# Per-batch normalisation inside the latent attention, and a threshold search of two bits per step

**Trace summary.** One profiled execution on the slowest core, in us unless ns is written; L12 is line 12 of the kernel. 1 busy time (PEld: TensorE's weight loads), 2 busy tenths in 40 slices (PEclk: granted clock), 3 DMA queues, 4 the chain that ended last, 5 costly groups with the idle time before them and its releaser, 6 DMA issues. The chain is left out here.

```text
span 2885.7 us, 39492 instructions
## 1 busy us (share of the span) xinstructions
PE 2283.3 (79%) x13142; PEld 1653.5 (57%) x13143; DVE 1914.4 (66%) x3472; ACT 1191.4 (41%) x2857; POOL 402.1 (14%) x399
## 2 busy tenths in 40 slices
PE   3899999999999997388599799994056888632697
PEld 2555555555555554277488799993044444331576
DVE  5788888887878875865633455555557888776333
ACT  2445444444444442321022455551046777530132
POOL 0000000000000000200072322203530000032243
PEclk9999999999999998698799899997567999865699
DMA  3466666676666766300000544422433221141132
GB/s 130 102 150 152 155 155 148 148 170 138 154 151 143 155 144 134 102 0 0 0 1 2 142 134 126 131 90 75 104 125 67 45 42 24 51 143 40 51 95 60
DMA packets 129676, 287.17 MB, mean 100 GB/s; under 512 B 28408, under 2 KB 63723, under 8 KB 129020
## 3 DMA queue, kind: packets, MB, share of 16 engines
q1 hardware_dynamic: 111335, 240.51, 34.4%
q0 software_dynamic: 16464, 44.18, 6.0%
q10 hardware_dynamic: 1733, 0.64, 0.1%
HBM read 90.00 MB, written 39.19 MB: 45 GB/s over the span
## 5 line engine op out<-in xcount | busy, mean ns | idle before, releaser
L503 ACT ACTIVATE probs<-tile,neg_max 128x1178 f32<-128x1178 f32 x256 | 318.6, 1244 | 487.2 <-DVE neg_max L551 487.2
L551 DVE TENSOR_REDUCE neg_max<-tile 128x1 f32<-128x1178 f32 x256 | 351.6, 1374 | 157.0 <-PE tile L365 156.8
L405 PE MATMUL out_acc<-probsT,v_pair 128*64 128x256 f32 (+1 forms) x2560 | 385.6, 401 | 29.2 <-DMA probsT<-probs_blocks 29.2
L560 DVE STREAM_TRANSPOSE probs_blocks<-probs 128x1152 f32<-128x1152 f32 x256 | 342.1, 1336 | 0.0
L364 PE MATMUL tile<-k_high_low,q_high_twice 128*128 128x512 f32 (+1 forms) x768 | 291.5, 380 | 9.0 <-ACT probs L503 6.7
L365 PE MATMUL tile<-k_high_low,q_low 128*128 128x512 f32 (+1 forms) x768 | 252.0, 358 | 0.0
L405 PEld LDWEIGHTS out_acc<-probsT,v_pair 128*64 128x64 f32 (+1 forms) x2560 | 142.6, 136 | 165.5 <-issue 86.3
L364 PEld LDWEIGHTS tile<-k_high_low,q_high_twice 128*128 128x128 f32 x768 | 145.6, 190 | 128.2 <-issue 99.8
L1881 ACT ACTIVATE c_exps<-c_s,c_neg_max 128x154 f32<-128x154 f32 x512 | 192.7, 407 | 19.9 <-DVE c_neg_max L1928 18.2
L365 PEld LDWEIGHTS tile<-k_high_low,q_low 128*128 128x128 f32 x768 | 147.1, 192 | 23.6 <-issue 0.2
L1047 PE MATMUL ex_h<-ex_x_hi,ex_w_hi 128*128 128x384 f32 (+1 forms) x512 | 159.5, 311 | 1.0 <-DVE ex_x_lo L1391 1.0
(11 more groups left out here) (419 smaller groups left out, 5524.9 us busy)
## 6 DMA issues: line engine op xcount, KB each, us to landing
probsT<-probs_blocks SPq DMA_DIRECT2D x768, 144.0 KB, 3.7
probsT<-probs_blocks SPq DMA_DIRECT2D x256, 160.0 KB, 3.0
ex_stage<-in_L_ffn_ew SPq DMA_DIRECT2D x48, 512.0 KB, 3.8
y_rows<-ex_y POOLq DMA_DIRECT2D x16, 640.0 KB, 3.2
q_stack<-q_hi SPq DMA_DIRECT2D x16, 512.0 KB, 8.4
w_stage<-in_L_ffn_W SPq DMA_DIRECT2D x16, 512.0 KB, 3.9
x_sb<-in_x SPq DMA_DIRECT2D x4, 1024.0 KB, 12.4
xn_rows<-ln_rows SPq DMA_DIRECT2D x8, 512.0 KB, 2.8
```

Source lines behind the costliest of these rows:

```text
L405: ins = pe.matmul(outp[h * DH:(h + 1) * DH, 0:256], v[0:rows(c), (t // 4) % 2, c, h * DH:(h + 1) * DH], pT[0:rows(c), t % 2, :, c, 2 * h:2 ...
L503: act.activation(probs[:, n % PROBS, 0:KEYS], tile[(5 * t + j) % 2][:, 0:KEYS], ACT.Exp, bias=neg_max[:, t % 2, j:j + 1], accum_out=sums[: ...
L551: dve.tensor_reduce(neg_max[:, t % 2, j:j + 1], tile[(5 * t + j) % 2][:, 0:KEYS], AX.X, ALU.max, negate=True).then_inc(maxed, 1)
L560: dve.transpose(pb[:, t % 2, :, 0:KC - 1, j, :].rearrange("p b c r -> p c b r"), probs[:, n % PROBS, 0:(KC - 1) * P].rearrange("p (c b r) ...
```

**Old kernel.**

- median of three runs: 2887.2 us (2886.8 to 2894.88)
- profiled execution, its span: 2887.37 us, 2885.7 us
- busy over the span: PE 79%, DVE 66%, ACT 41%, POOL 14%
- first product of the attention starts: 62.40 us
- window 80 to 330 us: PE 232.25 busy of 250, DVE 201.10, granted clock 0.97
- window 605 to 880 us: PE 266.19 busy of 275, DVE 224.64, granted clock 1.00
- search, first to last instruction: 2558.33 to 2653.12 us
- in it, window 2558.3 to 2621.3 (weights being split): DVE 45.99 busy of 63, POOL 37.76 in 16 instructions
- in it, window 2621.3 to 2653.2: DVE 17.52 busy of 31.9, POOL 0

**Task.**

```python
def layernorm(x, w, b):                      # of the attention
    mu = jnp.mean(x, axis=-1, keepdims=True); var = jnp.var(x, axis=-1, keepdims=True)
    return (x - mu) * jax.lax.rsqrt(var + EPS) * w + b
# latents: x, 4 x 1024 x 256, normalised once before; contexts: ctx_1024, 4 x 154 x 256
xn, ln = layernorm(ctx, ln_m_w, ln_m_b), layernorm(_layernorm(x), ln_l_w, ln_l_b)
q = ln @ Wq                                  # 8 heads of 64
k, v = jnp.split(jnp.concatenate([xn, ln], axis=-2) @ Wkv, 2, axis=-1)
x = x + (softmax(q k^T * 64 ** -0.5) v) @ Wout
...
pT = softmax(xt @ Wg).T                      # last layer: 8 experts x 4096 tokens
_, top_idx = jax.lax.top_k(pT, 512)          # the 512 best tokens of each expert
```

**Modification.**

`embed` is gone. `latent_attention` loads batch 0 and the weights of queries, keys and values first, then the other three batches and `Wout`. Batch 0 is normalised, turned and copied before the slots; DVE then takes the statistics of the other three, ahead of its part in the first queries, keys and values. Behind slot 0 come the inverses and the context rows of batches 1 to 3. The latents of each later batch are done in six units in six slots (batch 1 in slots 2 to 7, batch 2 in 14 to 19, batch 3 in 30 to 35): DVE scales two or three row tiles for every second slot into unused blocks of `probs_blocks`, PE turns half of them at the end of each slot into `misc`, ACT copies, and the next use of `misc` waits for that copy. Only the contexts of batches 2 and 3 go through DRAM. The last layer's search takes two bits per step: three candidates are compared, counted and summed together, 15 steps, written out without a loop.

```diff
-def embed(nc, io, x_sb, ident, kv2, kv_late, w_q, w_kv, w_out, att_loaded):
...
+def latent_attention(nc, io, x_sb, ident, kv2, w_q, w_kv, w_out, kv_ctx):
+    CT = TB + 2
+    GROUPS = ((0, 3), (3, 6), (6, TB))
+    LATER = {1: 2, 2: 14, 3: 30}
...
+        def later_unit(t):
+
+            for b, t0 in LATER.items():
+                if t0 <= t < t0 + 6:
+                    return b, (t - t0) // 2, (t - t0) % 2
+            return None
+
+        def row_block(b, j):
+
+            if b == 0:
+                return first_rows[:, j]
+            return pb[:, :, 1 + j % 3, KC - 1].rearrange("p k j r -> p k (j r)")
...
+                load_x(0)
+                sp.dma_start(w_q[:, :, :], io["L0_xattn_Wq"].rearrange("(k p) n -> p k n", p=P)).then_inc(w_loaded, 16)
+                sp.dma_start(w_kv[:, :, :], io["L0_xattn_Wkv"].rearrange("(k p) n -> p k n", p=P)).then_inc(w_loaded, 16)
+                for b in range(1, B):
+                    load_x(b)
+                sp.dma_start(w_out[:, :, :], io["L0_xattn_Wout"].rearrange("(q p) n -> p q n", p=P)).then_inc(w_loaded, 16)
                 for t in range(SLOTS):
-                    if t in (16, 32):
-                        b = t // 16 + 1
-                        sp.wait_ge(v_made, (t // 4) * 2)
-                        sp.wait_ge(q_made, t // 2)
-                        sp.dma_start(kv2[:, b % 2, :, :], kv_late[b - 2].rearrange("p (k n) -> p k n", k=KD)).then_inc(kv_loaded, 16)
+                    if t == 1:
+                        sp.wait_ge(ctx_kept, 4)
+                        sp.dma_start(kv_ctx.rearrange("p (b k n) -> p b k n", b=2, k=KD), ctx_late).then_inc(ctx_stored, 16)
+                        sp.wait_ge(ctx_stored, 16)
+                    if t in (LATER[2], LATER[3]):
+                        b = later_unit(t)[0]
+                        sp.wait_ge(v_made, (b - 1) * 8)
+                        sp.wait_ge(q_made, (b - 1) * 8)
+                        sp.dma_start(kv2[:, b % 2, :, N:KEYS], kv_ctx[:, (b - 2) * KD * S:(b - 1) * KD * S].rearrange("p (k n) -> p k n", k=KD)).then_inc(ctx_back, 16)
...
+                def turn_rows(b, g, k, dst):
+                    for j in range(*GROUPS[g]):
+                        o = (j - GROUPS[g][0]) * P
+                        ins = pe.transpose(dst[:, o:o + P], row_block(b, j)[:, k], ident[:, :])
+                    ins.then_inc(rows_turned, 1)
+
+                def turn_ctx(rows_of, dst):
+                    for k in range(KD):
+                        pe.transpose(dst[:, k * 256:k * 256 + P], rows_of[:, 0, k], ident[:, :])
+                        ins = pe.transpose(dst[:, k * 256 + P:k * 256 + S], rows_of[0:S1, 1, k], ident[0:S1, 0:S1])
+                    ins.then_inc(ctx_turned, 1)
...
                 def spread_recip(t):
                     pe.wait_ge(inverted, t + 1)
                     wait(pe, y_added, t)
+                    if later_unit(t + 2) is not None:
+                        b, g, k = later_unit(t + 2)
+                        pe.wait_ge(kv_done, b * 6 + 2 * g + k + 1)
+                    elif t == 0:
+                        pe.wait_ge(ctx_kept, 4)
...
+                pe.wait_ge(identity_made, 2)
+                for g in range(3):
+                    pe.wait_ge(rows_ready, g + 1)
+                    for k in range(KD):
+                        turn_rows(0, g, k, tile[(2 * g + k) // 3][:, (2 * g + k) % 3 * 512:(2 * g + k) % 3 * 512 + 512])
+                pe.wait_ge(ctx_ready, 1)
+                turn_ctx(first_rows[:, TB:CT], misc)
                 pe.wait_ge(w_loaded, 48)
+                pe.wait_ge(kv_done, 6)
+                pe.wait_ge(ctx_kept, 1)
...
+                            if t in (12, 28, 44):
+                                pe.wait_ge(kv_done, (t - 12) // 16 * 6 + 12)
+                                wait(pe, ctx_back, (t - 12) // 16 * 16)
...
+                    if later_unit(t) is not None:
+                        b, g, k = later_unit(t)
+                        pe.wait_ge(rows_ready, b * 3 + g + 1)
+                        wait(pe, y_added, t - 2)
+                        turn_rows(b, g, k, misc)
+                    if t == 0:
+                        pe.wait_ge(ctx_ready, 4)
+                        turn_ctx(ctx_rows[:, 0], misc)
+                        turn_ctx(ctx_rows[:, 1], outp)
+                        pe.wait_ge(ctx_kept, 2)
+                        turn_ctx(ctx_rows[:, 2], misc)
...
+                def keep_rows(b, g, k, src):
+                    act.wait_ge(rows_turned, b * 6 + 2 * g + k + 1)
+                    if b >= 2:
+                        act.wait_ge(v_made, (b - 1) * 8)
+                        act.wait_ge(q_made, (b - 1) * 8)
+                    a, n = GROUPS[g][0] * P, (GROUPS[g][1] - GROUPS[g][0]) * P
+                    act.activation(kv2[:, b % 2, k, a:a + n], src[:, 0:n], ACT.Identity,
+                                   bias=lw[:, 1, k:k + 1], scale=lw[:, 0, k:k + 1]).then_inc(kv_done, 1)
+
+                def keep_ctx(b, src):
+                    act.wait_ge(ctx_turned, b + 1)
+                    for k in range(KD):
+                        dst = kv2[:, b, k, N:KEYS] if b < 2 else ctx_late[:, b - 2, k, :]
+                        ins = act.activation(dst, src[:, k * 256:k * 256 + S], ACT.Identity,
+                                             bias=mw[:, 1, k:k + 1], scale=mw[:, 0, k:k + 1])
+                    ins.then_inc(ctx_kept, 1)
...
+                    if later_unit(t) is not None:
+                        keep_rows(*later_unit(t), misc)
+                    if t == 0:
+                        roots(2)
+                        roots(3)
+                        for b in range(1, B):
+                            keep_ctx(b, outp if b == 2 else misc)
...
+                def normal_rows(b, g):
+                    for j in range(*GROUPS[g]):
+                        ins = normal(row_block(b, j), x_sb[:, b * TB + j, :].rearrange("p (k c) -> p k c", k=KD), P, b * CT + j)
+                    ins.then_inc(rows_ready, 1)
+
+                def normal_ctx(b):
+                    for u, r in ((0, P), (1, S1)):
+                        out = first_rows[0:r, TB + u] if b == 0 else ctx_rows[0:r, b - 1, u]
+                        ins = normal(out, ctx_all[0:r, u, b, :].rearrange("p (k c) -> p k c", k=KD), r, b * CT + TB + u)
+                    ins.then_inc(ctx_ready, 1)
...
+                statistics(0)
+                inverses(0, 1, 0)
+                for g in range(3):
+                    normal_rows(0, g)
+                normal_ctx(0)
+                for b in range(1, B):
+                    statistics(b)
...
+                        if j == 0 and later_unit(t) is not None and later_unit(t)[2] == 0:
+                            b, g, _ = later_unit(t)
+                            dve.wait_ge(rows_turned, b * 6 + 2 * g)
+                            normal_rows(b, g)
...
+                    if t == 0:
+                        inverses(1, B, 2)
+                        for b in range(1, B):
+                            normal_ctx(b)
...
+class PairThreshold:
...
+                    pairs = bits[:, 2:32].rearrange("p (s h) -> p h s", h=2)
+                    step.done(dve.memset(self.thr[:, :], 0))
+                    step.done(dve.tensor_copy(above[:, 0, :], pairs[:, 1, :]))
+                    step.done(dve.tensor_copy(above[:, 1, :], pairs[:, 0, :]))
+                    step.then(dve.tensor_tensor(above[:, 2, :], pairs[:, 0, :], pairs[:, 1, :], ALU.bitwise_or))
+                    for i in range(15):
+                        step.then(dve.tensor_tensor(cand[:, :, :], self.thr[:, :].rearrange("p (c e) -> p c e", c=1).broadcast_to([P, 3, E]),
+                                                    above[:, :, i:i + 1].broadcast_to([P, 3, E]), ALU.bitwise_xor))
+                        for c in range(3):
+                            ins = dve.tensor_tensor(hit[:, c], self.key[:, :, :], self.spread(cand[:, c, :].bitcast(F32)), ALU.is_ge)
+                            step.done(ins)
+                        step.wait()
+                        step.done(dve.tensor_reduce(part[:, :, :], hit[:, :, :, :], AX.X, ALU.add))
+                        dve.wait_ge(self.totalled, i + 1)
+                        step.then(dve.scalar_tensor_tensor(out=kept[:, :, :], in0=tot[:, 0:3 * E].rearrange("p (c e) -> p c e", c=3),
+                                                           scalar=self.cap - 0.5,
+                                                           in1=above[:, 0:1, i:i + 1].broadcast_to([P, 3, E]), op0=ALU.is_ge, op1=ALU.mult))
+                        with nc.allow_low_precision(reason="a sum of at most three equal powers of two, exact as an integer"):
+                            step.then(dve.tensor_reduce(change[:, :], kept[:, :, :].rearrange("p c e -> p e c"), AX.X, ALU.add))
+                        step.then(dve.tensor_tensor(self.thr[:, :], self.thr[:, :], change[:, :], ALU.bitwise_xor))
+
```

(190 more changed lines are left out.)

**Forecast.** DVE and loads were taken to bound the start, PE the attention after it; 15 us net from the normalisation and 19 us from the search gave 2887 - 15 - 19 = 2853 us, 8 times in 10 between 2834 and 2873.

**After the run.** The kernel now needs 1.4% less time.

The changed kernel takes 2847.32 us (median of four runs, 2841.16 to 2853.03) against 2888.36 us before (four runs), a ratio of 0.9857 with a 95% interval of 0.9843 to 0.987: 41 us faster. The profiled execution took 2853.03 us, its span is 2851.3 us; the two profiled executions differ by 34.3 us.

A forecast was written before the change was run, and what follows sets the result against it.

The forecast's parts named there:

- The signs: Whole kernel: faster by over 0.3% at 0.92, within 0.3% at 0.05, slower by over 0.3% at 0.03.
- The earlier start: Before the attention: DVE's first key-copy split begins near 31 us instead of 66.8, 36 us gained.
- The work behind slot 0: Behind slot 0: DVE's 30 inverses and three contexts' rows, about 9 us, then PE's turning; 11 us given back.
- The units in the slots: Attention slots: 48 row transposes cost PE about 6 us, late row normalising and copy waits about 4 us.
- the 4 us allowed for late rows on DVE and for waits: In the slots: late row normalising on DVE and waits for the copies cost about 4 us.
- the net of the normalisation: Start and attention together: 36 us gained less what is given back leaves 15 us gained.
- The search: Last layer's search: 76 us instead of 94.8, above the 63 us the weights need; 19 us gained.
- free step: Search: a pair step without holds takes about 3.65 us, 55 in all, against 2.47 us per old step.
- the holds: Search: POOL's sixteen weight splits stay and draw out DVE's instructions by some 21 us.
- The way to the other side: Units hold PE 2 us each (36 us), slot 0 costs 15, holds eat search's gain: about 2902 us; slower: 0.03.

**Why the prediction was nearly right, and which terms were mis-sized.**

The main cause of the 41 us is two separate gains: the slots of the attention start 38 us earlier and give back about half of that, and the search settles its 30 bits in 15 rounds without a loop. Making the search settle two bits per step, written out, in the kernel before takes it from 2886.34 to 2862.72 us (23.6 us); moving the normalisation alone makes it 2869.2 us (17.1 us). Together they give 40.7 us. The forecast was 34 us (15 from the normalisation, 19 from the search), with 2853 us for a measured 2847.32. The signs and the two gains held; the path of the first gain was read wrongly in part, and four sizes were off.

- **The earlier start** was put at 36 us, by way of DVE: only the statistics of the other three batches would still stand ahead of its first split of a key copy, which was forecast near 31 us and came at 29.72 instead of 66.81, 37.1 us earlier. But that split did not set the start in the trace: from the first product at 24.20 us PE was busy for 13.39 of the 13.40 us to the first scores, so the statistics ran beside its products. The gain is that of the first product, 62.40 to 24.20 us, and the first scores moved by the same 38.2 us (75.83 to 37.67). That the way through DVE gave nearly the same number is partly luck. Nor did DVE and loads alone set the time before: there DVE sat idle for 3.29, 3.17 and 3.17 us until PE had turned a batch's rows, and PE for 6.34 us ahead of the first product, until the block of the normalisation, with its store of the late batches, had ended.
- **The work behind slot 0** was put at 11 us and was too small: DVE's inverses and rows at about 9 us, which was right (55.27 to 63.62, 8.35 us), and the rest of the 11 us for PE's turning, which took 3.83 us (63.67 to 67.50). That DVE has its part in the next keys to finish first, so that it comes to this work only 3.2 us after PE's last product, was put at nothing. PE stands idle for 11.64 us there, and is busy for 5.86 of 17.5 us at a granted clock of 0.70. With that work left out, slot 1 starts 14.2 us earlier, the first write into x comes 11.9 us earlier and the last 12 to 15 us. By the first write 15.0 of the 38.2 us are gone; the 3 us beyond the 11.9 are lost without that work too.
- **The units in the slots** were put at 10 us and cost 2.5 to 5.4, by what is lost from the first write into x to the last in four traces of kernels that hold them (5.4 in the changed kernel, 3.7 and 4.2 with one bit per step, looped and written out, about 2.5 without the work behind slot 0). A unit's transposes take little (three in 0.30 us before the next scores issue, in a window with a granted clock of 1.00), and the copy, 0.67 us, runs beside those scores, so the 4 us allowed for late rows on DVE and for waits were too much. No run left the units out, so their price is read from these shifts alone. The two terms that were given back, 11 and 10 us, were off in opposite directions, and that the net of the normalisation, 15 us for a measured 17.1, came out close is partly luck.
- **The search** was put at 76 us and took 73.7. Its free step was forecast at 3.65 us and is 3.65 us. The mis-sized term is the holds, the time by which POOL's splitting of the weights draws DVE's instructions out: 21 us were carried over from the old loop, 18.5 were seen, and 14.6 both with the search changed alone and without the work behind slot 0. Each pair step has 2.1 us without a tensor_tensor on DVE, in which a split of 2.34 us on POOL can pass nearly free: all 16 splits drew an instruction out in the old search, 13, 11 and 11 in these three.
- **What pays in the search** was not told apart by the forecast. With one bit per step written out, the search takes 87.7 us instead of 94.4 and the kernel 2862.09 us instead of 2869.2: writing out is worth 7 us, most of it 0.33 us that DVE stands idle at the loop's end (17 times in the old search, 5.6 us); halving the rounds is worth the other 14.

The way to the other side, in which every unit holds PE for a round of turn and copy and the holds eat the search's gain, did not come: units cost 0.1 to 0.3 us each on average (2.5 to 5.4 us over 18), not 2.

**What to carry to other kernels.**

Work that a pipeline needs late should not stand in front of its first stage, but moving it is only free where another engine's work covers it: in the tail of a full slot two or three transposes and their copy cost 0.1 to 0.3 us, behind the first slot, where nothing runs beside it, the same kind of work costs its whole chain, here 14 us. In a serial search count the free step, and beside it the loop's end and the other engines' holds; in the old search these were 0.3 us of a free step of 2.5 us, and 0.7 us per step on average. Check a milestone at each stage, since the profiled pair moved by 4.3 us in a stage that the change doesn't touch.

**What the runs showed of the hardware.**

While POOL subtracts 128 x 1024 elements in 2.34 us, a tensor_tensor on DVE can last up to 2.61 us instead of 0.42, but the long reductions of the new search never exceeded 0.953 us (those of the old one 0.421) and the scalar_tensor_tensor that reads PSUM never 0.183, also where they ran wholly within a split; after POOL's last split no instruction is stretched. In all six traces every instruction of the search that lasts over 0.05 us longer than the shortest of its kind and line is a tensor_tensor that overlaps a split. So the hold goes by the kind of DVE instruction, and the sum of holds by how the two engines' periods fall together: summed over the stretched instructions, beyond their usual duration, 23.0 and 22.7 us with thirty looped steps, 22.6 with thirty written out, 18.6, 14.8 and 14.8 with the same fifteen pair steps in three kernels. That POOL's reads are the cause was read from the coincidence in time; no run took POOL's work away.

The Trainium skill, "SBUF — State Buffer", section "Who interferes with whom", says that a DVE instruction with two SBUF inputs contends with a GpSimd instruction that reads SBUF, and that a tensor_reduce on trn2 never does; the traces agree, with up to 2.61 us instead of 0.42 for the one and 0.953 us, its unheld time, for the other.
